# Attention and ternary FFN block on 8 cores: values and output projection in plain fp32 instead of split fp32r, with new engine orders

**Trace summary.** How to read it: one execution, slowest core, us unless ns; L and a number is a source line. 1 busy time by engine, 2 the same in 40 slices (tenths; PEclk the granted TensorE clock), 3 DMA queues, 4 the chain that set the end, 5 groups by cost and what they waited for, 6 DMA issues and landing times.

```text
span 98.0 us, 1789 instructions; the slowest of 8 cores (93.3 to 98.0 us)
## 1 busy us (share of the span) xinstructions
PE 79.2 (81%) x558; PEld 50.2 (51%) x558; DVE 71.0 (72%) x156; ACT 52.6 (54%) x90; POOL 48.9 (50%) x45
## 2 busy tenths in 40 slices
PE   0001799999699599999939999988899999999960
PEld 0000465587488377675818746534665444374610
DVE  3043037428999999796899958899986996698940
ACT  5220111043056472743993994975955799898000
POOL 4000257549599959519000999999753970000000
PEclk9999999999999999888886588888888888888886
DMA  2978999999999999930599970000000000000033
GB/s 51 206 218 293 336 324 321 316 335 331 320 349 333 320 320 349 329 125 7 110 265 213 298 286 14 0 0 0 7 0 0 3 0 0 0 3 7 0 107 107
DMA packets 4617, 16.18 MB, mean 165 GB/s; under 512 B 512, under 2 KB 1152, under 8 KB 4480
## 3 DMA queue, kind: packets, MB, share of 16 engines
q1 hardware_dynamic: 4464, 15.99, 52.2%
q10 hardware_dynamic: 144, 0.07, 0.3%
HBM read 15.54 MB, written 0.52 MB: 164 GB/s over the span
## 4 chain that ended last, share of the span: by engine, by line
PE 64%; DVE 17%; DMA 8%; issue 3%; ACT 3%; SPq 1%; DVEq 1%; ACTq 0%
PE bank L790 12%; DMA emb_sb<-in_w_emb 8%; PE bank L742 7%; PE bank L812 6%; PE bank L709 6%; PE bank L685 5%; PE bank L629 4%; PE bank L659 3%; PE bank L653 3%; PE bank L639 3%; PE bank L655 3%; DVE x_lo L885 2%; PE bank L671 2%; PE bank L619 2%; DVE w_raw L1016 2%
## 5 line engine op out<-in xcount | busy, mean ns | idle before, releaser
L466 POOL TENSOR_SCALAR w_int<-w_raw,w_scale 128x1408 int16<-128x1408 f32 (+1 forms) x10 | 17.3, 1738 | 3.0 <-DVE w_scale L1006 1.6
L430 POOL TENSOR_TENSOR w_qkv_lo<-w_qkv_raw,w_qkv_hi 128x512 fp32r<-128x512 f32 (+1 forms) x6 | 11.1, 1852 | 2.8 <-ACT w_qkv_hi L506 2.4
L790 PE MATMUL bank<-w_raw,y_t 128*128 128x512 bf16 (+3 forms) x56 | 12.1, 379 | 0.2 <-ACT y_t L578 0.2
L629 PE MATMUL bank<-emb_sb,pack_sb 128*32 128x256 f32 x32 | 4.3, 632 | 9.4 <-DMA emb_sb<-in_w_emb 9.4
L963 DVE TENSOR_REDUCE top<-bank 128x2 f32<-128x512 f32 x16 | 9.9, 682 | 2.1 <-PE bank L685 2.1
L549 ACT ACTIVATE junk<-w_raw 128x1408 int8<-128x1408 f32 (+1 forms) x8 | 11.3, 1417 | 0.0
L426 POOL TENSOR_SCALAR w_qkv_hi<-w_qkv_raw 128x512 fp32r<-128x512 f32 (+1 forms) x6 | 5.8, 978 | 10.8 <-DMA w_qkv_raw<-in_w_qkv 10.8
L655 PE MATMUL bank<-w_qkv_hi,x_lo 128*128 128x512 f32 x24 | 10.1, 421 | 0.9 <-DVE x_lo L885 0.9
L653 PE MATMUL bank<-w_qkv_hi,x_hi 128*128 128x512 f32 x24 | 10.6, 442 | 0.0
L540 ACT ACTIVATE probs_t<-bank 128x512 f32<-128x512 f32 x16 | 8.4, 602 | 2.9 <-PE bank L718 2.8
L659 PE MATMUL bank<-w_qkv_lo,x_hi 128*128 128x512 f32 x24 | 9.0, 437 | 0.0
(11 more groups left out here) (130 smaller groups left out, 173.3 us busy)
## 6 DMA issues: line engine op xcount, KB each, us to landing
w_raw<-in_w SPq DMA_DIRECT2D x8, 704.0 KB, 23.0
w_raw<-in_w SPq DMA_DIRECT2D x3, 768.0 KB, 10.1
emb_sb<-in_w_emb SPq DMA_DIRECT2D x4, 512.0 KB, 9.4
w_qkv_raw<-in_w_qkv SPq DMA_DIRECT2D x4, 512.0 KB, 16.0
w_qkv_raw<-in_w_qkv SPq DMA_DIRECT2D x4, 256.0 KB, 11.3
wout_raw<-in_w_out SPq DMA_DIRECT2D x1, 1024.0 KB, 22.3
x_in<-in_x SPq DMA_DIRECT2D x2, 256.0 KB, 3.6
w_raw<-in_w SPq DMA_DIRECT2D x1, 512.0 KB, 8.3
```

Source lines behind the costliest of these rows:

```text
L430: pool.tensor_tensor(unit(w_qkv_lo, k), unit(w_qkv_raw, k), unit(w_qkv_hi, k).bitcast(F32), ALU.subtract)\
L466: pool.tensor_scalar(int_piece(k), flat(src), w_scale[:, m:m + 1], 0.0, ALU.mult, ALU.add)\
L629: ins = pe.matmul(bank[BANK[name, k]][HD * c:HD * c + HD, 0:2 * P], cond_cols[:, c, :], emb_sb[:, k, c, :], start=True, stop=True)
L790: ins = pe.matmul(bank[BANK[name, k]][:, 0:width], y_t[:, q, t * P:(t + 1) * P], w[:, q, lo:lo + width], start=(q == 0), stop=(q == KC - 1))
```

**Timings so far.**

| | us |
|---|---|
| time, median of 2 runs | 100.2 (99.42 to 100.98) |
| the profiled execution's own time | 99.8 |
| its span on the slowest core (core 5) | 98.0 |
| spans of cores 0 to 3 | 93.3 to 95.1 |
| TensorE busy, core 5 | 79.2 (81%) |
| VectorE busy | 71.0 (72%) |
| ScalarE busy | 52.6 (54%) |
| GpSimd busy | 48.9 (50%) |

**Task.**

```python
def attention(x, emb, W_emb, b_emb, g_norm, W_qkv, g_q, g_k, W_out):
    scale, shift = split(emb @ W_emb + b_emb, 2)
    xn = rms_norm(x, g_norm) * (1.0 + scale) + shift
    q, k, v = heads_of(xn @ W_qkv)
    q, k = rms_norm(q, g_q), rms_norm(k, g_k)
    attn = softmax(einsum('bhqd,bhkd->bhqk', q, k) * d ** (-0.5))
    o = merge_heads(einsum('bhqk,bhkd->bhqd', attn, v))
    return o + o @ W_out

def act_quant(x):                      # per token
    scale = 127.0 / clip(max(abs(x), axis=-1), EPS)
    return clip(round(x * scale), -128, 127) / scale

def weight_quant(w):                   # one scale for the whole matrix
    scale = 1.0 / clip(mean(abs(w)), EPS)
    return clip(round(w * scale), -1, 1) / scale

def ffn(y, w1, w2, w3):
    h = silu(act_quant(y) @ weight_quant(w1).T) * (act_quant(y) @ weight_quant(w3).T)
    return act_quant(h) @ weight_quant(w2).T

out = x + ffn(attention(x, cond, ...), w1, w2, w3)
```

**Patch.** Values are made by four plain fp32 matmuls for each token tile (`v`) straight from `x_mod` and the raw weights, and the w_out product by plain fp32 matmuls (`proj`) straight from the scaled O and the raw weights. The splits of the value weights, of w_out and of O are gone, and so is `pre`: each half has two denominator products. w_qkv comes in twelve transfers of 256 KB instead of four of 256 KB and four of 512 KB. The lists of all engines, the takers of shared steps and the banks are new; half 1 of the heads now goes first. The denominator tiles have memory of their own. Left out below: the new lists of SyncE and ScalarE, the new banks, the removed branches of the split steps, and the old lists of VectorE and TensorE.

```diff
-QKV_UNITS = [(0, 0, 1), (0, 1, 2), (0, 2, 3), (0, 3, 4), (1, 0, 2), (1, 2, 4), (2, 0, 2), (2, 2, 4)]
+QKV_UNITS = [(0, 0, 1), (0, 1, 2), (0, 2, 3), (0, 3, 4), (1, 0, 1), (1, 1, 2), (1, 2, 3), (1, 3, 4), (2, 0, 1), (2, 1, 2),
+             (2, 2, 3), (2, 3, 4)]
...
-SUMMED = (0,)
...
     "pool": """
-        w_hi 0 / w_lo 0 / x_lo 0 / w_hi 1 / w_hi 2 / w_lo 2 / w_lo 3 / w_hi 5 / w_lo 5 / w_hi 7 / w_lo 7 / w_hi 6
-        w_lo 6 / eye 1 / eye 0 / eye 3 / wo_hi 0 / eye 2 / wo_lo 0 / wo_hi 2 / wo_hi 3 / wo_lo 1 / wo_lo 2 / pre 1
-        pre 3 / pre 0 / round 3 / round 0 / round 7 / round 2 / round 4 / o_lo 0 / round 5 / o_lo 1 / round 6 / round 8
-        round 10 / round 9
+        x_lo 2 / x_lo 1 / w_lo 5 / w_hi 1 / w_lo 1 / eye 0 / eye 3 / eye 1 / round 1 / round 3 / round 2 / round 7
+        round 4 / round 5 / round 6 / round 10 / round 9
     """,
...
     "dve": """
...
+        picks 0 / vecs 0 / square_x 1 / keep_e 2 / newton_x 0 / mod 2 / norm_x 0 / norm_x 1 / w_hi 2 / keep_e 1 / w_lo 2
+        mod 1 / mod_x 1 / w_hi 4 / mod 0 / mod_x 0 / w_lo 4 / x_lo 0 / w_lo 6 / w_hi 7 / w_lo 7 / mod 3 / x_hi 3
+        x_lo 3 / w_hi 0 / w_lo 3 / reduce 2 / reduce 3 / w_lo 0 / newton 1 / norm 2 / norm 3 / reduce 1 / reduce 0
+        keep_qk 2 / newton 0 / norm 1 / norm 0 / max 13 / max 14 / max 12 / max 15 / keep_v 1 / max 10 / max 8 / max 11
+        max 9 / max 7 / max 4 / max 6 / max 5 / mean 1 / max 0 / max 1 / max 3 / max 2 / w_abs 1 / eye 2 / w_abs 10
+        mean 0 / w_abs 8 / turn_d 1 / w_abs 9 / clip 3 / scale_o 2 / turn_d 0 / scale_o 3 / scale_o 0 / clip 2
+        w_abs 11 / scale_o 1 / y_scale 0 / mean 2 / clip 6 / bf_y 0 / clip 4 / y_more 0 / y_scale 1 / y_more 1 / clip 8
+        clip 10 / bf_y 1 / mul 1 / mul 0 / hmax 1 / hmax 0 / mul 2 / h_pre 0 / hmax 2 / h_scale 0 / out_scale 0
+        round_h 1 / mul 5 / mul 3 / bf_h 2 / hmax 3 / hmax 5 / mul 4 / hmax 4 / mul 6 / h_pre 1 / hmax 6 / h_scale 1
+        round_h 6 / round_h 4 / bf_h 5 / bf_h 4 / keep_h 6 / keep_h 5 / bf_h 3 / add 0 / out_scale 1 / add 1 / add 3
...
     "pe": """
...
+        emb 2 / sum_e 2 / emb 1 / turn_x 2 / turn_x 1 / turn_x 0 / sum_e 1 / emb 0 / qb 4 / qb 5 / turn_x 3 / sum_e 0
+        qa 4 / qa 5 / qa 12 / qa 13 / emb 3 / qb 9 / qb 8 / qa 9 / sum_e 3 / qb 13 / qa 8 / qa 11 / qb 12 / qa 10
+        qb 10 / qb 15 / qb 11 / qa 14 / qb 14 / qa 15 / qa 7 / qa 0 / qb 7 / qa 1 / qa 6 / qb 6 / qa 2 / qa 3 / qb 2
+        qb 3 / qb 1 / qb 0 / v 6 / v 7 / turn_qk 2 / turn_qk 3 / v 5 / v 4 / smax 3 / v 3 / turn_qk 0 / v 1 / smax 2
+        turn_qk 1 / v 0 / smax 1 / v 2 / total 1 / turn_m 1 / smax 0 / st 3 / st 2 / turn_m 0 / pv 3 / st 0 / total 0
+        den 3 / den 2 / st 1 / den 0 / pv 2 / pv 0 / den 1 / pv 1 / proj 3 / proj 2 / proj 1 / proj 0 / total 2 / proj 7
+        proj 5 / proj 4 / turn_y 0 / proj 6 / gate_up 2 / gate_up 0 / gate_up 3 / gate_up 1 / turn_y 1 / gate_up 4
+        gate_up 5 / gate_up 6 / gate_up 11 / gate_up 10 / gate_up 7 / gate_up 8 / gate_up 9 / turn_h 2 / turn_h 0
+        gate_up 12 / turn_h 1 / gate_up 13 / out 2 / out 1 / out 0 / turn_h 6 / turn_h 5 / turn_h 4 / out 6 / out 5
+        turn_h 3 / out 4 / out 3
     """,
...
-        w_qkv_hi = sb("w_qkv_hi", [P, 3, KC, 512], F32R)
+        w_qkv_hi = sb("w_qkv_hi", [P, 2, KC, 512], F32R)
+        den_col = sb("den_col", [P, 2, 512])
+        den_row = sb("den_row", [P, 2, 512])
...
-        with nc.sbuf_tensor("wout_raw", [P, KC, D], F32) as wout_raw:
-            pass
-        wout_lo = sb("wout_lo", [P, KC, D], F32R)
-        wout_hi = sb("wout_hi", [P, KC, D], F32R)
+        wout_raw = sb("wout_raw", [P, KC, D])
...
+                elif name == "v":
+                    c, t = divmod(k, 2)
+                    use = ("qkv", 4 + t)
+                    first, last = first_of((name, k)), last_of((name, k))
+                    if first:
+                        wait_free(*use)
+                    pe.wait_ge(*drained("turn_x", c))
+                    pe.wait_ge(wqkv_loaded[unit_of(2, c)], 16)
+                    ins = pe.matmul(bank[BANK[use]][:, :], x_mod[:, c, t * P:(t + 1) * P], w_qkv_raw[:, 2, c, :], start=first,
+                                    stop=last)
+                    if last:
+                        ins.then_inc(full[BANK[use]], 1)
...
-                    summed = name == "den" and half in SUMMED
-                    if summed:
-                        for r in range(QUADS):
-                            pe.wait_ge(*made("pre", QUADS * half + r))
-                    else:
-                        pe.wait_ge(*drained("st", latest("act", "exp", [QUADS * k + r for r in range(QUADS)])))
...
-                            weights = probs_sum[:, r, :] if summed else probs_t[:, QUADS * k + r, :]
                             ins = pe.matmul(bank[BANK[use]][HD * r:HD * r + HD, c * TOKENS:(c + 1) * TOKENS], part,
-                                            weights[:, c * TOKENS:(c + 1) * TOKENS], start=first and c == 0, stop=last,
-                                            skip_group_check=True)
+                                            probs_t[:, QUADS * k + r, c * TOKENS:(c + 1) * TOKENS],
+                                            start=first and c == 0, stop=last, skip_group_check=True)
...
-                elif name in ("ph", "pl"):
-
+                elif name == "proj":
                     t, c = divmod(k, 4)
                     use = ("proj", t)
                     first, last = first_of((name, k)), last_of((name, k))
                     if first:
                         wait_free(*use)
-                    at_ = slice(t * P, (t + 1) * P)
-                    pe.wait_ge(*made("wo_hi", c))
-                    if name == "ph":
-                        pe.wait_ge(*made("o_hi", 2 * (c // 2) + t))
-                        pe.matmul(bank[BANK[use]][:, :], o_hi[:, c, at_], wout_hi[:, c, :], start=first, stop=False)
-                        pe.wait_ge(*made("wo_lo", c))
-                        ins = pe.matmul(bank[BANK[use]][:, :], o_hi[:, c, at_], wout_lo[:, c, :], start=False, stop=last)
-                    else:
-                        pe.wait_ge(*made("o_lo", 2 * (c // 2) + t))
-                        ins = pe.matmul(bank[BANK[use]][:, :], o_lo[:, c, at_], wout_hi[:, c, :], start=first, stop=last)
+                    pe.wait_ge(*made("eye", c))
+                    pe.wait_ge(*scaled(2 * (c // 2) + t))
+                    ins = pe.matmul(bank[BANK[use]][:, :], o_t[:, c, t * P:(t + 1) * P], wout_raw[:, c, :], start=first,
+                                    stop=last)
                     if last:
                         ins.then_inc(full[BANK[use]], 1)
                 elif name == "total":
...
-                    for t in range(TT):
-                        dve.wait_ge(*filled("qkv", 4 + t))
...
```

More of the change, by code:

```diff
@@ L33 @@
     "sp": """
[L34 to L37, removed]
+        load_x 1 / load_emb 2 / load_x 0 / load_emb 1 / load_qkv 2 / load_emb 0 / load_qkv 4 / load_qkv 6 / load_emb 3
@@ L38 @@
+        load_qkv 7 / load_qkv 5 / load_ffn 6 / load_qkv 3 / load_qkv 0 / load_qkv 1 / load_ffn 3 / load_qkv 11
+        load_ffn 7 / load_qkv 10 / load_ffn 4 / load_qkv 9 / load_qkv 8 / load_ffn 0 / load_ffn 5 / load_ffn 1
+        load_ffn 2 / load_out 0 / load_ffn 10 / load_ffn 8 / load_ffn 9 / load_ffn 11 / store 0 / store 1 / store 3
+        store 2
     """,
     "pool": """
-        w_hi 0 / w_lo 0 / x_lo 0 / w_hi 1 / w_hi 2 / w_lo 2 / w_lo 3 / w_hi 5 / w_lo 5 / w_hi 7 / w_lo 7 / w_hi 6
@@ L52 @@
-        silu 5 / silu 6 / keep_h 2 / bf_h 1 / keep_h 0 / keep_h 1 / round_h 5 / round_h 6 / bf_h 5
+        square_x 0 / rs_x 0 / mod_x 2 / x_hi 2 / keep_e 0 / x_hi 1 / w_hi 6 / x_hi 0 / keep_e 3 / w_hi 5 / mod_x 3
+        w_abs 6 / w_hi 3 / square 2 / square 3 / rs_qk 1 / w_abs 3 / square 1 / square 0 / w_abs 7 / rs_qk 0 / keep_qk 3
+        w_abs 4 / keep_qk 0 / w_abs 0 / keep_qk 1 / w_abs 5 / keep_v 0 / keep_m 1 / w_abs 2 / exp 13 / exp 12 / exp 14
+        exp 15 / exp 10 / keep_m 0 / exp 9 / exp 11 / exp 8 / exp 1 / exp 3 / exp 0 / exp 2 / round 0 / exp 5 / exp 6
@@ L53 @@
+        exp 4 / exp 7 / clip 0 / clip 1 / table 0 / clip 7 / clip 5 / round_y 0 / round 11 / keep_y 0 / round 8 / silu 1
+        round_y 1 / silu 0 / clip 11 / keep_y 1 / silu 2 / clip 9 / silu 3 / silu 5 / round_h 0 / round_h 2 / bf_h 0
+        silu 4 / bf_h 1 / keep_h 2 / silu 6 / keep_h 1 / keep_h 0 / round_h 5 / bf_h 6 / round_h 3 / keep_h 4 / keep_h 3
     """,
     "dve": """
-        picks 0 / vecs 0 / square_x 1 / newton_x 0 / norm_x 1 / norm_x 0 / mod 0 / keep_e 1 / x_hi 0 / mod 1 / mod_x 1
@@ L93 @@
 BANKS = {
[L94 to L98, removed]
+    "emb": [0, 1, 0, 2], "sum_e": [0, 1, 0, 2], "turn_x": [3, 2, 0, 1], "qkv": [4, 5, 0, 3, 1, 0],
+    "turn_qk": [4, 7, 3, 2], "smax": [1, 7, 5, 2, 7, 3, 0, 4, 2, 6, 3, 5, 2, 3, 6, 7],
+    "st": [0, 7, 6, 5, 0, 1, 5, 7, 3, 2, 7, 1, 6, 3, 0, 4], "turn_m": [0, 4], "pv": [2, 4], "den": [6, 2],
```

(62 more changed lines are left out.)

33 lines of the change are left out of this document (removed).

**After the run.** Change in run time: -9.3%.

| | before | after |
|---|---|---|
| time, median of all runs, us | 100.8 (99.42 to 102.47, 10 runs) | 90.56 (89.89 to 98.63, 11 runs) |
| span of the slowest core, profiled execution | 98.0 | 89.1 |
| span of the median core | 94.1 (cores 4 and 5, at a granted clock of 0.88, left out) | 88.2 |
| mean granted TensorE clock by core | 0.875 to 0.982 | 0.998 to 1.000 |
| TensorE / VectorE / GpSimd busy on the slowest core | 79.2 / 71.0 / 48.9 | 73.8 / 64.7 / 20.4 |

The ratio is 0.907, with a 95% interval of 0.901 to 0.913.

A forecast was written before the change was run, and what follows sets the result against it. The stretch around w_out was taken as bound not by TensorE but by waits for VectorE, with GpSimd's sums ahead. 3.2 us less there plus 0.6 us in the chain ahead made 3.8 us less: about 96.5 us, range 93.3 to 99.8.

The forecast's parts named there:

- the stretch around the w_out product: From the last product with V to gate/up: 12.8 us now, 9.6 us after, so 3.2 us less.
- the head of the program: Start of the program: less split work on GpSimd and VectorE should make it slightly faster; counted as nothing.
- Attention: Chain ahead of the last product with V: loses the wait for sums, gains denominators, 0.6 us less.
- the estimate of 0.87 us: TensorE: one full plain fp32 product was estimated to cost as much as sixteen plain records of 32 columns, 0.87 us.
- a scale of O that isn't ready: Between the last product with V and gate/up: about 0.8 us allowed for waiting on this VectorE step.
- the splits of O: VectorE, between the last product with V and gate/up: one rounding of O priced at 0.80 us.
- The prediction's rival: VectorE's and ScalarE's weight clips gate the FFN; 3.2 us stay a wait; about 102.5 us; slower by over 2%: 0.08.
- real wait for the sums of weights: Chain ahead of the last product with V: GpSimd's sums take 2.83 us, some 1.5 us of it real, lost.
- a fourth denominator product: TensorE, in the chain ahead of the last product with V: the added denominator step costs 0.9 us.
- the dearer products of the values: TensorE, value products: 1.4 us more, beside VectorE's maxima that already fill that stage, so counted as nothing.

**Why the prediction was too timid.**

The prediction was 96.5 us, in a range of 93.3 to 99.8 us; the time is 90.56 us. The direction was right, and so was the size of its largest term, the stretch around the w_out product. What failed: the head of the program was put at nothing and gave 1.4 us; the FFN behind the first gate/up product was not in the sum and gave 1.1 us; nothing was added for the slowest core, though the sum was read on an ordinary one; and the whole gain was put down to the removed work, with no term for the new orders, while under the old orders that work brought none. Attention, priced at 0.6 us less, gave nothing.

**The cause of the gain.** The removed work pays only where the lists of the engines let it. With all the new work but the old orders the kernel took 98.3 us, a ratio of 1.005 (0.998 to 1.012) to the kernel before. With the new orders and all of the old work it took 98.9 us, where the kernel before took 99.8 us (the median of seven runs, the best of which took 96.8 us). With both it took 90.4 us beside them. One reason is shown by a change of order alone: VectorE's old list clips FFN weights between the steps that scale O, so taking other steps away leaves TensorE waiting (1.73 us) for the same step behind the same clip. Moving the clips behind the scalings, and nothing else, took the kernel with the new work from 98.3 to 96.2 us (on two chips, on which the kernel before took 100.3 and 99.8 us). The other 5.8 us to 90.4 us belong to the rest of the new orders and were not taken apart by runs. On the median cores they stand as 1.8 us in the head, 0.5 us in attention, 0.9 us from the first w_out product to gate/up and 1.1 us in the FFN; the new list also takes the heads' half first whose denominators are turned early.

**What is left open.** The kernel with new orders and old work is held back by its own list: it asks for the sums of weights before GpSimd has them and idles for 4.18 us, and attention takes 17.8 us in it against 11.8 us. Put back one at a time into the new kernel, the splits of O and w_out cost 2.9 us and those of the values 1.3 to 1.7 us. Added up, an estimate from these two runs, the new orders with these splits and without the sums would take about 95 us. So the new orders may well gain some us over the kernel before without these two changes of work; no run shows it.

**From the last product with V to gate/up: predicted from 12.8 to 9.6 us, right in size.** The median core went from 12.8 to 9.8 us. TensorE's share was read well from the denominator products: one plain fp32 product took 0.86 us (four records, two products, in 1.72 us in the chain of waits of the kernel after), against the estimate of 0.87 us. One term came out by luck: the sum had 0.8 us for a scale of O that isn't ready, and there is no such wait at the start of the w_out product; five of the eight cores wait 0.90 to 0.94 us in the middle of it instead, for VectorE's sum of FFN weights. With the w_out product alone split again this stretch is 2.4 us longer and the kernel 2.9 us slower (93.3 us), so the shorter chain counts in the new order. The Trainium skill, in "FP8 and Floating Point Precision", section "TensorE Precision Notes", says that true fp32 makes four passes through the array; the trace agrees roughly, since a fp32r matmul of 512 columns took 0.23 us and the plain one 0.86 us, 3.7 times as long.

**The argument behind it was wrong where it took the change of work for the cause.** The prediction priced the splits of O as time on the chain. Under the old orders, with only the w_out product plain, the same stretch grew from 12.8 to 14.2 us: the 2.99 us of idling remained, the plain products are dearer, and where the clock fell to 1.2 GHz after the stall twelve records took 7.84 us against 5.39 us at full clock. The prediction's rival, that weight clips and not O hold back the FFN, names the right engine and the right steps, though they act by delaying the scaling of O; it holds for the old list and not for the new one.

**Attention: predicted 0.6 us less, measured 0.1 us more.** From the start of the first exponential to that of the last product with V it took 11.7 us before and 11.8 us after. The sum had 1.5 us of real wait for the sums of weights, against 0.9 us for a fourth denominator product. That wait was mis-sized: with the sums alone removed under the old orders this stretch grew by 0.7 us, nearly the full price of the fourth product. What the sums had held back was the rounding of FFN weights behind them. VectorE's first clip waits for it and stands ahead of the turned denominators; on core 0 it started at 57.68 instead of 59.33 us, 1.2 us earlier counted from the first exponential. With the last product with V 0.7 us later, the time from it to the first w_out product fell from 4.0 to 2.1 us. The clip before, and then without the sums:

```profile
59.33 0.53 DVE L1016 TENSOR_SCALAR w_raw<-w_int 128x1408 bf16<-128x1408 int16 x1 [0.21 <-POOL w_int L466]
57.68 0.53 DVE L1065 TENSOR_SCALAR w_raw<-w_int 128x1408 bf16<-128x1408 int16 x1 [0.21 <-POOL w_int L491]
```

**The head: predicted nothing, measured 1.4 us.** The first exponential starts at 47.0 us instead of 48.3 us on the median core. The new orders carry it whatever the work: it starts at 46.9 us with all the old work put back, and at 49.0 us with the new work under the old orders. Nearly all of it, 1.3 us, stands at the first matmul, which starts at 7.2 us instead of 8.5 us (median cores): it waits for embedding weights ahead of which the new list of transfers sends one piece of x, the old one two. So the traces put the gain on the order of the first transfers; no run changed that order alone. The removed splits, which the prediction expected to help the head a little, did not outweigh the dearer products of the values, which it put at nothing: with the values split again in the new kernel the first exponential starts 39.0 us behind the first matmul, against 39.8 us, so plain values cost the head some 0.8 us on balance.

**The FFN: predicted nothing, measured 1.1 us.** From gate/up to the end the median core took 21.1 us before and 19.9 us after; it took 21.0 to 21.3 us in every kernel with the old orders and 19.9 to 20.0 us in every one with the new. In the traces, on core 0, y of the second token tile was cast in 0.93 us before, while GpSimd rounded w2 pieces (73.43 to 78.80 us), and TensorE waited 0.59 us for it; after, the same cast took 0.28 us. The two pairs of lines, before and then after:

```profile
76.45 0.93 DVE L925 CAST y_b<-y_i 128x512 bf16<-128x512 int16 x1
77.44 0.40 PE L778 MATMUL bank<-ident_b,y_b 128*128 128x128 bf16 x4 [0.59 <-DVE y_b L925]
```

```profile
71.04 0.28 DVE L872 CAST y_b<-y_i 128x512 bf16<-128x512 int16 x1
71.61 0.39 PE L748 MATMUL bank<-ident_b,y_b 128*128 128x128 bf16 x4
```

How much of the 1.1 us this is was not isolated.

**The term that was missing: from the median core to the slowest.** These stretches add up to 5.4 us and the median core's span fell by 5.9 us (94.1 to 88.2 us); the time fell by 9 to 10 us. The prediction took 3.8 us, read on core 0, off a time that is the slowest core's. How far the time stands above the median core's span fell as well. Over 33 runs of the kernel before on three chips the distance was 5.1 us, over 16 of the kernel after 2.6 us (medians); in the runs that the ratios compare it was 3.2 and 2.5 us. Some 1.8 us of each lie between the slowest core's span and the time. So this term is 0.7 to 2.5 us. Two things are seen in the traces that can part cores. First, the clock: the stall ahead of the w_out product left cores 0 to 3 at a granted clock of 0.83 to 0.85 in the stretch from 60 to 70 us before, and at 1.00 after; no run isolates its share. Second, GpSimd and VectorE meet differently on each core: with the sums alone removed, one core's normalization step of 32 elements lasted 2.26 us beside a GpSimd subtraction, and the heads were turned 3.5 us later than on another core, 1.9 us of it from a later start. With the values' splits put back into the new kernel the distance grew from 2.5 to 3.6 us (four runs, on another chip), while the median core's span rose by less than 1 us (88.4 against 87.8 us), and the two slowest cores had such steps of 0.94 and 1.29 us, though a third core with one of 1.17 us was not late. That the values' splits widen the distance is shown by this run; that it is by these meetings is not.

**What to carry to other kernels.**

In a kernel of fixed in-order lists, price a removed step together with what stands before and behind it in its list: here 19 us of removed GpSimd work, with VectorE's and ScalarE's splits beside it, gained nothing (ratio 1.005) under the old lists, 2.1 us once the scaling of O stood ahead of the weight clips, and the rest only with all the new lists. When a change brings both less work and new orders, run the new work in the old order before crediting either, and look at the first transfers too: 1.3 us stood there. Where the time is the slowest of eight cores, add a term for its distance from the median core, 5.1 us before and 2.6 us after in this case (medians of all runs); a sum read on an ordinary core leaves it out.

**What the runs showed of the hardware.**

VectorE steps with two SBUF tensor inputs ended just behind the GpSimd instruction that had started before them. Core 0 of the kernel before, first normalization:

```profile
29.00 2.40 POOL L430 TENSOR_TENSOR w_qkv_lo<-w_qkv_raw,w_qkv_hi 128x1024 fp32r<-128x1024 f32 x1
29.97 1.47 DVE L825 SCALAR_TENSOR_TENSOR nt_qk<-ss_qk,r_qk 128x32 f32<-128x32 f32 x1
31.37 1.06 POOL L426 TENSOR_SCALAR w_qkv_hi<-w_qkv_raw 128x1024 fp32r<-128x1024 f32 x1
31.48 0.98 DVE L828 TENSOR_TENSOR nt_qk<-nt_qk,r_qk 128x32 f32<-128x32 f32 x1
```

The first ended at 31.44 us, the subtraction at 31.40 us; the second at 32.46 us, GpSimd's rounding at 32.43 us. After the change, with GpSimd idle there, the same steps took 0.19 us each. The Trainium skill, in "SBUF — State Buffer", section "SBUF: two separate sides", says that a VectorE step with two SBUF inputs and a GpSimd step that reads SBUF take a shared pair of ports as an exclusive lock for the whole instruction, so that the one that starts second is blocked; these lines agree with it.

A stall of 2.99 us on TensorE was followed by a granted clock of 0.50 (1.2 GHz) on one core and of 1.00 (2.4 GHz) on another in the same execution, so its price differs by core: 7.84 against 5.39 us for the same twelve records.
